# Where the low half of V is made: from TensorE and ScalarE to VectorE

### What is the reference?

```
x = x + attention(layernorm(x))      # 8 x 512 x 128, 16 heads of 64, causal, RoPE on q and k
    q, k, v = x Wq + bq, x Wkv + bkv
    probs   = softmax(mask(rope(q) rope(k)^T / 8));  out = (probs v) Wo + bo
x = x + ffn(layernorm(x))            # a shared GEGLU plus the one of 8 experts with the largest logit
```

### What does the change do?

In the steps of the loop, `v_low` on VectorE subtracts the high half from the PSUM bank, which it scales on the way, and writes the low half. The helper existed; the first group of all used it already. TensorE's `v_rest`, ScalarE's `v_second`, the scaled negative identity and its load go.

```
-            def v_second(G, c, par, at):
-                _, bank = at
-                act.wait_ge(vrest, 2 * (G - 1) + c + 1)
-                nc.scalar.activation(v_parts[:, par, 1, 2 * c:2 * c + 2, :].rearrange("p t d -> p (t d)"), ps_m[:, bank, :],
-                                     ACT.Copy, scale=V_DOWN).then_inc(v2, 1)
...
-                                if t == SLOT_OF[(V01, V23)[c]] + 1:
-                                    v_second(G, c, (hg + 1) % 2, chunk_at(b, hg, (V01, V23)[c], last))
...
                         if t == 0:
 
                             normalise(g - 1, 1)
+                        if not tail:
+                            for c in range(2):
+                                if t == SLOT_OF[(V01, V23)[c]] + 1:
+                                    v_low(g + 1, c, (hg + 1) % 2, chunk_at(b, hg, (V01, V23)[c], last)[1])
                         if not (last and j + 1 >= BSTEPS):
                             pt_low(BSTEPS * b + j + 1, j + 1)
...
-            def v_rest(G, c, par, bank):
-
-                pe.wait_ge(v1, 2 * G + c + 1)
-                high = v_parts[:, par, 0, 2 * c:2 * c + 2, :].rearrange("p t d -> p (t d)")
-                nc.tensor.matmul(ps_m[:, bank, :], neg_up[:, :], high, start=False, stop=True, skip_group_check=True).then_inc(vrest, 1)
...
-                        if not (last and hg == NG - 1):
-                            for c in range(2):
-                                if t == SLOT_OF[(V01, V23)[c]] + 1:
-                                    v_rest(g + 1, c, (hg + 1) % 2, chunk_at(b, hg, (V01, V23)[c], last)[1])
```

More of the change, by code:

```diff
@@ L136, in attention @@
     causal = sb("causal", [P, SEQ], BF16)
-    neg_up = sb("neg_up", [P, P], F16)
     neg = sb("neg", [P, P], F16)
@@ L241, in attention @@
         v2 = sem("v2")
-        vrest = sem("vrest")
         scored = sem("scored")
@@ L283, in _ @@
                              (bo_s[:, :], bo.rearrange("(e o) -> e o", o=1)),
-                             (causal[:, :], tables["causal"]), (neg_up[:, :], tables["neg_up"]), (neg[:, :], tables["neg"]), (wg_s[:, :], tables["wg"])):
+                             (causal[:, :], tables["causal"]), (neg[:, :], tables["neg"]), (wg_s[:, :], tables["wg"])):
                 sp.dma_start(dst, src).then_inc(in_w, 16)
@@ L636, in _ @@
                 v_first(0, c, 0, first_chunk(5 + c), True)
-            act.wait_ge(in_w, 112)
+            act.wait_ge(in_w, 96)
             nc.scalar.activation(probs[2][:, :].bitcast(BF16).rearrange("p (g m) -> p g m", m=EMB), wo_raw, ACT.Square,
@@ L869, in _ @@
                                         ALU.subtract).then_inc(rlo, 1)
-            dve.wait_ge(in_w, 112)
+            dve.wait_ge(in_w, 96)
             scales(1, ps_s[:, 1, 0:1], wonorm, woscaling, 13)
@@ L1115, in _ @@
                 project(kind, hg, m % 2)
-            pe.wait_ge(in_w, 112)
+            pe.wait_ge(in_w, 96)
             for k in range(2 * NG):
@@ L1758 @@
         "bqk": bqk[0].transpose(2, 0, 1), "bv": a["L0_attn_bkv"][H * D:].reshape(2 * GROUPS, P).T, "bo": a["L0_attn_bo"],
-        "rope": rope, "ident": np.eye(P, dtype=np.float32), "neg_up": (np.eye(P) * (-1.0 / V_DOWN)).astype(np.float16),
+        "rope": rope, "ident": np.eye(P, dtype=np.float32),
         "neg": -np.eye(P, dtype=np.float16),
```

### What does the profiler show before the change?

How to read it: one execution, slowest core, us unless ns; L and a number is a source line. 1 busy time by engine, 2 the same in 40 slices (tenths; PEclk the granted TensorE clock), 3 DMA queues, 4 the chain that set the end, 5 groups by cost and what they waited for, 6 DMA issues and landing times. The chain is left out here.

```text
span 961.7 us, 26010 instructions
## 1 busy us (share of the span) xinstructions
PE 867.1 (90%) x8761; PEld 649.9 (68%) x8761; DVE 752.0 (78%) x2079; ACT 753.2 (78%) x1990; POOL 759.5 (79%) x464
## 2 busy tenths in 40 slices
PE   3699999999999999999999999999996689999995
PEld 1366767766676667676667666676664567788884
DVE  4788888888888888888888788888886687666663
ACT  3689998999899999899989999989885456544442
POOL 3599889988988998899799889988899087255554
PEclk9799999999999999999999999999999799999998
DMA  8333433344343334343333333343373223223330
GB/s 278 67 67 68 99 84 87 82 112 92 76 98 76 75 88 114 88 91 73 94 67 68 89 74 80 79 100 85 88 225 147 66 67 105 72 39 42 46 44 7
DMA packets 75152, 84.06 MB, mean 87 GB/s; under 512 B 13456, under 2 KB 61584, under 8 KB 74768
## 3 DMA queue, kind: packets, MB, share of 16 engines
q1 hardware_dynamic: 68384, 78.19, 33.3%
q0 software_dynamic: 6640, 4.22, 3.2%
HBM read 18.43 MB, written 11.70 MB: 31 GB/s over the span
## 5 line engine op out<-in xcount | busy, mean ns | idle before, releaser
L571 ACT ACTIVATE probs<-masked,negmax 128x128 f32<-128x128 f32 (+3 forms) x512 | 291.3, 575 | 56.7 <-DVE negmax L746 56.2
L754 DVE TENSOR_TENSOR pt_lo<-ps_pt,pt_hi 128x384 f16<-128x384 f32 (+1 forms) x384 | 230.0, 599 | 100.1 <-ACT pt_hi L580 96.2
L746 DVE CUSTOM_DVE_ANT_0 masked<-ps_s,causal,exp_down 128x128 f32<-128x128 f32 (+3 forms) x512 | 268.1, 542 | 9.1 <-PE ps_s L1001 6.9
L1024 PEld LDWEIGHTS ps_o<-v_parts,pt_hi 128*128 128x128 f16 x2560 | 142.1, 98 | 98.9 <-DVE pt_lo L754 44.2
L1001 PE MATMUL ps_s<-stack 128*128 128x128 f16 (+3 forms) x1024 | 203.1, 301 | 5.8 <-DMA stack<-halves 5.5
L580 ACT CAST pt_hi<-ps_pt 128x384 f16<-128x384 f32 (+1 forms) x384 | 197.6, 514 | 8.5 <-PE ps_pt L1010 8.2
L1010 PE MATMUL ps_pt<-ident,probs 128*128 128x128 f32 x1280 | 203.5, 273 | 0.4 <-ACT probs L571 0.4
L1010 PEld LDWEIGHTS ps_pt<-ident,probs 128*128 128x128 f32 x1280 | 158.3, 141 | 41.0 <-ACT probs L571 7.4
L432 POOL TENSOR_TENSOR rot<-prod 128x1024 f32<-128x1024 f32 x62 | 146.5, 2362 | 43.3 <-issue 40.9
L1024 PE MATMUL ps_o<-v_parts,pt_hi 128*128 128x64 f16 x2560 | 164.2, 193 | 17.4 <-DVE pt_lo L754 15.0
L417 POOL TENSOR_TENSOR prod<-k_half,rope 128x1024 f32<-128x1024 f32 x64 | 149.8, 2362 | 21.5 <-ACT k_half L544 12.1
(11 more groups left out here) (191 smaller groups left out, 1922.7 us busy)
## 6 DMA issues: line engine op xcount, KB each, us to landing
stack<-halves SPq DMA_DIRECT2D x512, 96.0 KB, 2.2
we_raw<-w_experts_dram SPq DMA_DIRECT2D x8, 768.0 KB, 7.3
routed<-zero_row SPq DMA_DIRECT2D x13, 193.5 KB, 2.8
rows<-routed SPq DMA_DIRECT2D x39, 64.5 KB, 1.8
xn<-xn_t SPq DMA_DIRECT2D x9, 256.0 KB, 2.7
xt_all<-xt SPq DMA_DIRECT2D x9, 256.0 KB, 2.7
rope<-rope_dram SPq DMA_DIRECT2D x1, 2048.0 KB, 9.6
xt_raw<-xt_all SPq DMA_DIRECT2D x8, 256.0 KB, 3.0
```

What stands on the lines that cost most here:

```text
L571: last = nc.scalar.activation(probs[u][:, cols], masked[u][:, cols], ACT.Exp, bias=negmax[:, par, i, h:h + 1], scale=-1.0, accum_out=rowsu ...
L746: last = nc.vector.tensor_tensor_reduce(out=masked[u][:, cols], in0=ps_s[:, j % 2, cols], in1=causal[:, SEQ - P * (i + 1):], scale=exp_dow ...
L754: nc.vector.tensor_tensor(pt_lo[u][:, :, :].rearrange("p k q -> p (k q)"), ps_pt[:, j % 2, 0:len(UNITS[u]) * P], pt_hi[u][:, :, :].rearran ...
L1024: last = nc.tensor.matmul(out, pt[:, blk, :], v_parts[:, par, v, k, h * DHEAD:(h + 1) * DHEAD], start=(k == 0 and pt is pt_hi[u] and v == ...
```

### How fast was the old version?

| | |
|---|---|
| median of 3 runs | 965.23 us (964.38 to 965.41) |
| profiled execution | 964.06 us, span 961.7 us |
| busy in the stretch from 60 to 700 us (640 us of attention) | PE 608.80, ACT 585.09, POOL 577.44, DVE 541.56 us |
| granted TensorE clock in that stretch | 1.00 |
| longest waits there | DVE pt_lo for ACT pt_hi 89.1 us; ACT probs for DVE negmax 46.6 us |
| TensorE there | product of the V rest for ACT v_parts 13.0 us, value products for DVE pt_lo 9.5 us |

### Did it help?

The edit cost 2.0% of the run time.

The changed kernel takes 984.42 us (982.9 to 987.75, 4 runs) against 965.32 us of the kernel before on the same chip: the ratio is 1.0201, 95% interval 1.0182 to 1.0219. It is 19.1 us slower; the forecast was 973 us, 7.8 us slower than before. The profiled span grows from 961.7 to 982.5 us, 20.8 us; 1.9 us of this lie behind the last group's subtractions, a part that no kernel here changes and that takes 244.1 to 247.3 us in their profiled executions.

What follows compares the result with a forecast made beforehand. It took VectorE's tight schedule around the steps making V as the bound, once per head group: 0.65 us delay, less 0.3 to 0.4, net 0.2 to 0.3 us lost, 31 times, plus 8 us: 973 us, range 948 to 989.

Steps and rivals of the forecast that it cites:

- the first subtraction is free: Ahead of VectorE's operation at 323.42, whose wait for ScalarE is 0.75 us: the first subtraction fits there and costs nothing.
- the second one is on the path: Ahead of VectorE's operation at 325.57, without a gap: the second subtraction moves later operations and value products some 0.65 us back.
- the value products at 327.98 us: TensorE's next value products, taken to start right behind VectorE's work, which ends at 327.87, and to wait for it.
- TensorE's earlier arrival may give back 0.3 to 0.4 us: Per head group, TensorE freed of products arrives earlier, which may offset 0.3 to 0.4 us of the second subtraction's delay.
- the 0.65 us of each group: Delay of VectorE's operations at 325.57 and 327.32 by the second subtraction, some 0.65 us per head group.
- 0.2 to 0.3 us as net loss: Loss expected per head group after the give-back, 31 times: plus 8 us.
- The way to a faster kernel: VectorE's stretch starts earlier by the second subtraction's time and TensorE keeps half of 37 us: 946 us; faster 0.34.
- the 37 us of its removed products and waits: On TensorE, 62 removed products (24 us) and waits ahead of them (13 us): at most, if TensorE alone set the pace.

### Why was the prediction right in direction and too small?

**The cause.** Of the 19.1 us, 18.7 are the time of one VectorE operation per head group, the second of the two subtractions that make the low half of V. A head group has steps 0 to 11. From the `pt_lo` (the low half of the transposed probabilities) that VectorE makes in step 10 to the one of step 11 it waits for no other engine, and TensorE begins to load the weights of its value products 0.12 us behind the second one's end. The subtraction stands between the two and pushes everything after it back by 0.60 us in 31 groups. Moving that subtraction alone, and leaving the other low half with TensorE and ScalarE, took 985.15 us; adding an idle subtraction at the same place to the kernel before, with all products and copies kept, took 985.79 us. With that subtraction cut to 16 of its 512 columns the changed kernel took 969.4 us.

**Right: the first subtraction is free.** It was forecast to fit into the 0.75 us for which VectorE waited for ScalarE. Moved alone, it gave 965.08 us against 965.32 us.

**Right: the second one is on the path.** Its place, behind an operation that left no gap, and its duration of some 0.65 us were read from the rows of before. The record lasts 0.686 us; what it adds to the start of the next operation is 0.60 us, since successive operations of VectorE overlap in the records, by 0.09 us here. The forecast took the value products at 327.98 us in the trace of before for the next ones behind VectorE; those that it holds up first start at 326.24, behind the `pt_lo` of step 11.

**Wrong: "TensorE's earlier arrival may give back 0.3 to 0.4 us".** The forecast took this off the 0.65 us of each group, and no row stood behind the term. It gave back nothing: the rest of the group's period, from the `pt_lo` of step 11 to the next one of step 10, is 19.63 us before and after. TensorE's lead ends at the value products. Their first weight load starts 0.11 or 0.12 us behind the end of the `pt_lo` of step 11 in all 31 groups, in the kernel before as in the one after: TensorE already followed VectorE there. VectorE's stretch begins when ScalarE ends `pt_hi` (the high half, which `pt_lo` needs) in step 10, and from there to the `pt_lo` of step 11 come only operations in VectorE's own order; TensorE's removed products lie beside this chain and not in it. TensorE, which reached the wait earlier, only waited longer: with the second subtraction cut to 16 columns, where VectorE works nearly as before, its wait for `pt_lo` ahead of the value products was 31.2 us in 640 us, against 9.5 us before (44.9 us with the whole change).

Had that term been zero, the sum would have been 31 times 0.65, 20 us, and 985 us. The term, 31 times 0.35 or 10.9 us, makes nearly all of the 11.4 us between forecast and result; two smaller errors cancel by luck. The sum took 0.2 to 0.3 us as net loss where 0.65 less 0.3 to 0.4 is 0.25 to 0.35, and the charge was 0.60 us and not 0.65. The result lies in the stated range of 948 to 989 us because that range reaches from a gain to the whole charge, which says nothing for the mechanism.

**The way to a faster kernel, which did not happen:** TensorE keeping half of the 37 us of its removed products and waits, 946 us. With both low halves off TensorE and ScalarE, and the second subtraction cut to 16 of its 512 columns, the kernel took 969.4 us, still 4.1 us above before. The freed time brought nothing, whether VectorE was charged with 0.60 us per group, with some 0.09 us, or, where only the first subtraction moved, with nothing. That it could be worth something elsewhere in the group was not tried, and what sets the 19.63 us of the rest stays open.

**What the busy shares would have said.** In the 640 us of attention TensorE's products were busy for 95% (608.80 of 640 us), ScalarE for 91%, VectorE for 85%: by the averages, a change that unloads the first two and loads the third looks good. The Trainium skill, page "Perfetto Trace Analysis", section "Identifying the Most-Contended Engine", says to take the engine with the highest occupancy as the bottleneck and to optimize it first, and judges TensorE by its useful FLOPs and the busy share of its weight loads instead of its product time. The weight loads were busy for 69% here (444.74 of 640 us), and ScalarE has the highest share of the engines that the rule judges by occupancy; the change took it from 91% to 85% (546.46 us) and the kernel became slower, so the runs here do not bear this out. The next section of that page of the Trainium skill, "Optimization Strategy", adds that in some kernels the most-contended engine changes over time. The runs here agree: between the `pt_lo` of steps 10 and 11 VectorE sets the pace, and the half of the change that costs something falls there.

**What the trace's releasers would have said.** The kernel after shows 38.9 us in which TensorE's weight loads waited for the new low half of V, and it is easy to take this wait for the cause. The kernel with the idle subtraction has no such wait and is as slow; the one with the second subtraction cut to 16 columns still shows 24.5 us of it and loses only 4.1 us.

### What carries over to other kernels?

Before work moves to the engine with the lower busy share, look at its timeline in the steps where the work will stand: the same operation was free in a gap of 0.75 us and cost all of its 0.60 us one step later. Count freed time of another engine as gain only if that engine is on the chain there; if it waits behind the one that you load, as here, the sum has one term, the added time times the number of rounds. A cheap proof is to add an operation that nobody reads at that place, and to see whether the kernel slows by as much.

### What did the runs show of the hardware?

In the stretch without waits a VectorE operation cost less than its record lasts. The subtraction of 512 columns lasts 0.686 us, but the next operation starts 0.60 us after its start; with 16 columns it lasts 0.169 us and the next starts 0.09 us after its start. Between the two sizes the record grows by (686 - 169) / 496 = 1.04 ns per column.

The Trainium skill, page "VectorE: DVE Perf Modes", section "The TRN2 errata", gives a VectorE operation from PSUM 120 cycles and one per column at 0.96 GHz, by which 512 columns would last some 0.66 us, an estimate. The slope in these rows agrees (1 / 0.96 is 1.04 ns); the fixed part is 0.15 us in them, some 146 cycles at that clock, so the measured 0.686 us decides.
